# Two layers of an expert's network alternating on TensorE, product by product

## Chip, cores and metric

The kernel runs on one core of one Trainium2 chip. The metric is the device time of one execution in microseconds; the median of three runs of the kernel before is 582.44 us (581.80 to 582.77).

## What is computed

The input is 16 sequences of 512 rows with 128 features. Each row is normalized, goes through a state-space block and, beside it, through a mixture of eight experts of which two are taken per row; both results are added to the input.

```python
xn = layernorm(x)
# state-space block: phases from softplus, two cumulative sums along the sequence
phi = cumsum(omega_base * softplus((xn @ W_dt1 + b_dt1) @ W_dt2 + b_dt2))
content = (xn @ W_B + b_B) * xn
retrieved = (xn @ W_C + b_C) * (cumsum(content*cos(phi)) * cos(phi) + cumsum(content*sin(phi)) * sin(phi))
attn = retrieved @ W_out + b_out + D * xn
# mixture of experts, two of eight kept and their weights renormalized
probs = top2(softmax(xn @ Wg + bg))
h = gelu(xn @ W1[e] + b1[e])          # 128 -> 512, exact gelu
ffn = sum_e probs[:, e] * (h @ W2[e] + b2[e])   # 512 -> 128
out = x + attn + ffn
```

## The kernel before, in words

Up to about 290 us the kernel normalizes, gates, sorts the 8192 rows by their pair of experts into DRAM (`sorted_rows`) and computes the state-space block. The change touches the last stage, from there on: the experts.

The sorted rows are cut into 32 tiles of 256 rows (ST). A list of 91 items (N_ITEMS), computed on the chip, names for each item a tile and an expert. An item is two layers. Layer 1 multiplies the tile with the expert's W1 in four chunks of 128 hidden features (CH = 4); layer 2 multiplies the hidden values with W2 for two halves of 128 rows (HALF = 2), again over four chunks. Both use float16 pairs, a high and a low part, so that each product becomes three: high x high, high x low, low x high. Layer 1 is thus 12 products of 256 columns (L507 to L509), layer 2 24 products of 128 columns (L523 to L525, half 0 and then half 1, with the chunks inside).

The order of work on each engine is written out by hand, all loops over items unrolled:

- TensorE (PE): for each j, `layer1(j)`; every fourth j (j % 4 = 1, up to j = 53) `turn_group`, four transposes that turn the rows of the group of 512 that comes two groups later (L497); then `layer2(j - 2)`.
- ScalarE (ACT): `gelu(j)`, one instruction for each chunk (L677), where the first two wait for the first half of layer 1 and the last two for the second half (`l1_done`); then `hidden_high(j)`, the float16 high part of two chunks (L685); every fourth j `high` (L670) for a turned group.
- VectorE (DVE): `hidden(j)`, one high part (L990) and two low parts (L992, L995), each low part raising `hl_done`; every fourth j `keep_goes` (L980, L983) and `low` (L976) for a group; then `mix(j - 2)` (two instructions at L1004), which adds layer 2's result, weighted by the gate, to `mixed` and raises `mixed_done`.
- GpSimd (POOL): for each tile, behind `mixed_done` of an item some way ahead, two indirect DMAs that add `mixed` to the output (L377).

PSUM has eight banks: 0 and 1 for turned groups, 2 to 5 for layer 1 of an even and an odd item, 6 and 7 for layer 2 of an even and an odd item. Hidden values have three buffers (HR = 3).

Four waits on PE matter. `layer1(j)` waits for the group's low part (`xl_done`) and for the gelus of item j - 2 (`gelu_done`, L502). `layer2(j)` waits for the mix of item j - 2, whose PSUM bank it takes (`mixed_done` at least j - 1, L516), and for both low parts of its own hidden values (`hl_done`, L517). So in iteration j PE asks for the mix of item j - 4 and the hidden values of item j - 2, behind layer 1 of item j.

Of the kernel before, what the change touches and what calls it, by code (L numbers as in the profile page):

```python
# [27 lines left out]
P = 128  # L28
B, SEQ, D = 16, 512, 128
# [4 lines left out]
CH = FF // P  # L34
RANK = 32
ROW = D + 1 + E
HALF = 2
ST = HALF * P
S_TILES = TOK // ST
GT = 2  # L40
GROUP = GT * ST
GH = GT * HALF
N_GROUPS = TOK // GROUP
PAIRS = [(a, b) for a in range(E - 2) for b in (range(a + 1, E) if a % 2 == 0 else range(E - 1, a, -1))] + [(E - 2, E - 1)]
C = len(PAIRS)
N_ITEMS = K * S_TILES + C - 1
LATEST = C
XR = 4
HR = 3
# [8 lines left out]
def need(eng, sem, count):  # L58

    if isinstance(count, int) and count <= 0:  # L60
        return
    eng.wait_ge(sem, count)
# [16 lines left out]
def program(nc, x, W_B, b_B, W_C, b_C, W_dt1, b_dt1, W_dt2, b_dt2, omega, D_skip, W_out, b_out,  # L79
            W1, b1, W2, b2, Wg, bg, out):  # L80
    with ExitStack() as ctx:  # L81
        def sb(name, shape, dt=F32):
            return ctx.enter_context(nc.sbuf_tensor(name, shape, dt))
# [11 lines left out]
        ps = ctx.enter_context(nc.psum_tensor("ps", [P, 8, 512], F32))  # L95
# [7 lines left out]
        w1h, w1l = w1[:, 0:E * FF], w1[:, E * FF:]  # L103
        w2h = sb("w2h", [P, E * FF], F16)
        w2l = sb("w2l", [P, E * FF], F16)
# [80 lines left out]
        def cut(v, at, n, dt=F32):  # L186
# [16 lines left out]
        xh = cut(spent, at_spent, (S_TILES + 1) * ST, F16)  # L203
        xl = cut(spent, at_spent, (S_TILES + 1) * ST, F16)
        xs = [cut(heard, at, GH * ROW).rearrange("p (i c) -> p i c", i=GH) for _ in range(XR)]
        gel = [cut(heard, at, CH * ST).rearrange("p (c n) -> p c n", c=CH) for _ in range(2)]
        hh = [cut(heard, at, CH * ST, F16).rearrange("p (c n) -> p c n", c=CH) for _ in range(HR)]
        hl = [cut(heard, at, CH * ST, F16).rearrange("p (c n) -> p c n", c=CH) for _ in range(HR)]
# [35 lines left out]
        xt_done, xh_done, xl_done, l1_done, gelu_done, hh_act, hh_dve, hl_done, l2_done, mixed_done = (sem(n) for n in (  # L244
            "xt_done", "xh_done", "xl_done", "l1_done", "gelu_done", "hh_act", "hh_dve", "hl_done", "l2_done",
            "mixed_done"))
# [10 lines left out]
        def weight(w, w0, c):  # L257
            return w[:, c * P:(E - 1) * FF + (c + 1) * P][:, bass.ds(w0, P)]
# [124 lines left out]
        def _(pe):  # L383
# [35 lines left out]
            for i in range(4):  # L419
                part = slice(i * 512, min((i + 1) * 512, C * T))  # L420
                mm = nc.tensor.matmul(ps[:, i, 0:part.stop - part.start], ones16[:], classes[:, part],
                                      start=True, stop=True)
            mm.then_inc(counted, 1)
            for i in range(4):
                part = slice(i * 512, min((i + 1) * 512, C * T))
                mm = nc.tensor.matmul(ps[:, 4 + i, 0:part.stop - part.start], before[:], classes[:, part],
                                      start=True, stop=True)
# [20 lines left out]
            for g in range(U):  # L448
                mm = nc.tensor.transpose(ps[:, 5, g * P:(g + 1) * P],
                                         gates[:, g * 16:(g + 1) * 16, :].rearrange("p t e -> p (t e)"), ident[:])  # L450
# [46 lines left out]
                    mm = nc.tensor.transpose(ps[:, g % 2, s * P:(s + 1) * P], xs[g % XR][:, s, 0:D], ident[:])  # L497
                mm.then_inc(xt_done, 1)

            def layer1(j, w0, x0, halfway):  # L500
                pe.wait_ge(xl_done, min(j // (2 * GT) + 1, N_GROUPS))
                need(pe, gelu_done, CH * (j - 1))  # L502
                high, low = xh[:, bass.ds(x0, ST)], xl[:, bass.ds(x0, ST)]
                for c in range(CH):
                    o = ps[:, 2 + 2 * (j % 2) + c // 2, (c % 2) * ST:(c % 2 + 1) * ST]
                    hi, lo = weight(w1h, w0, c), weight(w1l, w0, c)
                    nc.tensor.matmul(o, hi, high, start=True, stop=False, skip_group_check=True)  # L507
                    nc.tensor.matmul(o, hi, low, start=False, stop=False, skip_group_check=True)  # L508
                    mm = nc.tensor.matmul(o, lo, high, start=False, stop=True, skip_group_check=True)  # L509
                    if c % 2 == 1:  # L510
                        mm.then_inc(l1_done, 1)
                    if c == 1:
                        halfway()

            def layer2(j, w0):
                need(pe, mixed_done, j - 1)  # L516
                pe.wait_ge(hl_done, 2 * (j + 1))  # L517
                his, los = ([weight(w, w0, c) for c in range(CH)] for w in (w2h, w2l))
                for h in range(HALF):
                    o = ps[:, 6 + j % 2, h * D:(h + 1) * D]  # L520
                    for c in range(CH):
                        a, b = (v[j % HR][:, c, h * P:(h + 1) * P] for v in (hh, hl))
                        nc.tensor.matmul(o, a, his[c], start=(c == 0), stop=False, skip_group_check=True)  # L523
                        nc.tensor.matmul(o, a, los[c], start=False, stop=False, skip_group_check=True)  # L524
                        mm = nc.tensor.matmul(o, b, his[c], start=False, stop=(c == CH - 1), skip_group_check=True)  # L525
                mm.then_inc(l2_done, 1)

            project(B // U - 1, U - 1)
            turn_group(0)
# [6 lines left out]
            columns = []  # L536

            def next_item():
                if len(columns) < N_ITEMS:
                    columns.append(item_values(pe, len(columns), 0, (E - 1) * FF, TOK))  # L540
            next_item()
            for j in range(N_ITEMS + 2):
                if j < N_ITEMS:
                    layer1(j, *columns[j], next_item)
                if j % (2 * GT) == 1 and j // (2 * GT) + 2 < N_GROUPS:
                    turn_group(j // (2 * GT) + 2)
                if j >= 2:
                    layer2(j - 2, columns[j - 2][0])

        @block.scalar  # L550
        def _(act):
# [502 lines left out]
```

## Time and profile before

| | |
|---|---|
| median of three runs | 582.44 us |
| profiled execution | 581.87 us, span of the core 579.9 us |
| PE matmuls busy | 471.5 us, 81% of the span, 3871 instructions |
| VectorE busy | 490.1 us, 85% |
| ScalarE busy | 373.3 us, 64% |
| GpSimd busy | 215.6 us, 37% |
| mean granted clock of TensorE | 0.926 |

Times in the profile are microseconds from the span's start. A busy PE means that a matmul is under way by a modelled end, and matmuls overlap; how fast they follow each other is seen from their starts alone. Line numbers (L507) are those of the kernel's file. A row of the timeline gives start, duration, engine, line, operation, output and inputs; merged rows carry a count behind the x.

### The profile page before, as it was taken

Reading aid. Unit: us, or ns where it says so; the run is one execution under the profiler, and the core shown is the slowest. Engines: PE = TensorE matmul, PEld = TensorE weight load, DVE = VectorE, ACT = ScalarE, POOL = GpSimd, SP = SyncE. Lnnn points to the kernel's source line nnn. Section 1 sums busy time; section 2 is a strip of 40 time slices with the busy share of each in tenths; the row PEclk is TensorE's granted clock in tenths of the full one; section 3 lists DMA queues with packets and bytes.
Section 4 is the critical chain, followed back from the end, with each engine's and each line's share of the span. In section 5 each row is a group of like instructions: output and inputs, shape, how many; then the busy total and the mean of one; then the engine's idle time right before and its main releaser. Section 6 shows DMA issues by size and latency. Waiting matters only on the chain. (4 is left out here: it accounts for less than half of the span.)

```text
span 579.9 us, 13586 instructions
## 1 busy us (share of the span) xinstructions
PE 471.5 (81%) x3871; PEld 347.2 (60%) x3872; DVE 490.1 (85%) x988; ACT 373.3 (64%) x701; POOL 215.6 (37%) x224
## 2 busy tenths in 40 slices
PE   0379902347669999999599999999999999999991
PEld 0379900011124544455378888888888888888881
DVE  5699779999999999999478888888888878788881
ACT  0248856349843333333289888888888888888880
POOL 1774400387777710000000000025545455454554
PEclk9999999555577999999789999999999999999997
DMA  8900000011112210000320010012322222222222
GB/s 269 315 27 1 1 1 0 10 36 52 54 48 85 86 51 36 36 36 36 117 58 21 22 42 22 21 31 40 45 24 24 27 21 24 25 24 25 21 25 23
DMA packets 24300, 27.00 MB, mean 47 GB/s; under 512 B 3952, under 2 KB 17072, under 8 KB 24240
## 3 DMA queue, kind: packets, MB, share of 16 engines
q0 software_dynamic: 11264, 8.69, 10.6%
q1 hardware_dynamic: 11104, 17.14, 9.2%
q8 instruction: 35, 0.57, 0.4%
q10 hardware_dynamic: 1872, 0.39, 0.3%
q14 instruction: 25, 0.20, 0.1%
HBM read 13.33 MB, written 12.88 MB: 45 GB/s over the span
## 5 line engine op out<-in xcount | busy, mean ns | idle before, releaser
L377 POOL DMA_INDIRECT out<-shared,goes x64 | 100.4, 1569 | 269.4 <-DVE shared L1004 256.0
L677 ACT ACTIVATE xnT<-ps,b1T,scl 128x256 f32<-128x256 f32 x364 | 176.1, 565 | 37.2 <-PE ps L509 36.3
L523 PE MATMUL ps<-w2h,xnT 128*128 x728 | 139.8, 218 | 1.1 <-DVE shared L1004 1.1
L525 PE MATMUL ps<-w2h,xnT 128*128 x728 | 137.9, 218 | 0.0
L524 PE MATMUL ps<-w2l,xnT 128*128 x728 | 137.7, 218 | 0.1
L507 PE MATMUL ps<-row,w 128*128 x364 | 100.7, 277 | 1.4 <-DVE row L976 0.6
L508 PE MATMUL ps<-row,w 128*128 x364 | 99.9, 275 | 0.0
L509 PE MATMUL ps<-row,w 128*128 x364 | 99.8, 274 | 0.0
L365 POOL DMA_INDIRECT sorted_rows<-row,pos x64 | 76.1, 1189 | 51.5 <-issue 51.5
L990 DVE TENSOR_SCALAR xnT<-xnT,scl 128x512 f16<-128x512 f32 x91 | 44.9, 494 | 41.6 <-ACT xnT L677 40.2
L524 PEld LDWEIGHTS ps<-w2l,xnT 128*128 128x128 f16 x728 | 70.3, 97 | 6.7 <-issue 0.3
L523 PEld LDWEIGHTS ps<-w2h,xnT 128*128 128x128 f16 x728 | 70.2, 96 | 6.5 <-issue 1.4
L992 DVE SCALAR_TENSOR_TENSOR xnT<-xnT,scl 128x512 f16<-128x512 f32 x91 | 68.4, 751 | 4.3
L525 PEld LDWEIGHTS ps<-w2h,xnT 128*128 128x128 f16 x728 | 70.5, 97 | 0.0
L995 DVE SCALAR_TENSOR_TENSOR xnT<-xnT,scl 128x512 f16<-128x512 f32 x91 | 67.8, 745 | 0.0
L685 ACT ACTIVATE xnT<-xnT,scl 128x512 f16<-128x512 f32 x91 | 66.6, 732 | 0.0
L1004 DVE SCALAR_TENSOR_TENSOR shared<-ps,xnT,shared 128x128 f32 x182 | 54.8, 343 | 1.5 <-PE ps L525 1.2
L655 ACT COPY acc<-ps 128x512 f32 (+1 forms) x16 | 9.4, 585 | 64.7 <-PE ps L476 64.7
L507 PEld LDWEIGHTS ps<-row,w 128*128 x364 | 35.4, 97 | 26.0 <-issue 20.4
L441 PE MATMUL ps<-xnT,wdt 128*128 (+1 forms) x32 | 30.7, 1068 | 18.9 <-ACT xnT L620 15.7
L476 PEld LDWEIGHTS ps<-wO,lnz 128*128 128x128 f32 x128 | 31.2, 327 | 21.1 <-DVE lnz L959 21.0
L476 PE MATMUL ps<-wO,lnz 128*128 128x128 f32 x128 | 34.1, 412 | 8.5 <-DVE lnz L959 8.5
(186 smaller groups left out, 800.1 us busy)
## 6 DMA issues: line engine op xcount, KB each, us to landing
xnT<-sorted_rows SPq DMA_DIRECT2D x16, 274.0 KB, 3.0
acc<-in_L_attn_x SPq DMA_DIRECT2D x4, 1024.0 KB, 8.4
out<-acc SPq DMA_DIRECT2D x16, 256.0 KB, 2.0
shared<-in_L_ffn_W SPq DMA_DIRECT2D x1, 2048.0 KB, 9.1
sorted_rows<-row,pos POOLq DMA_INDIRECT x64, 2.5
out<-shared,goes POOLq DMA_INDIRECT x64, 3.3
b2diag<-in_L_ffn_b SPq DMA_DIRECT2D x16, 4.0 KB
wB<-in_L_attn_W_B ACTq DMA_DIRECT2D x1, 64.0 KB, 6.6
```

What stands on the lines that cost most here:

```text
L365: nc.gpsimd.indirect_dma_start(sorted_rows, bass.IndirectOffsetOnAxis(ap=pos[:, t:t + 1].bitcast(U32), axis=0), row[:, t, :], None, bounds ...
L377: nc.gpsimd.indirect_dma_start(out, bass.IndirectOffsetOnAxis(ap=goes[:, i // GT, s % GH:s % GH + 1].bitcast(U32), axis=0), mixed[:, s * D ...
L507: nc.tensor.matmul(o, hi, high, start=True, stop=False, skip_group_check=True)
L508: nc.tensor.matmul(o, hi, low, start=False, stop=False, skip_group_check=True)
L509: mm = nc.tensor.matmul(o, lo, high, start=False, stop=True, skip_group_check=True)
L523: nc.tensor.matmul(o, a, his[c], start=(c == 0), stop=False, skip_group_check=True)
L524: nc.tensor.matmul(o, a, los[c], start=False, stop=False, skip_group_check=True)
L525: mm = nc.tensor.matmul(o, b, his[c], start=False, stop=(c == CH - 1), skip_group_check=True)
L677: nc.scalar.activation(gel[j % 2][:, c, :], ps[:, 2 + 2 * (j % 2) + c // 2, (c % 2) * ST:(c % 2 + 1) * ST], ACT.Gelu, bias=b1T[:, bass.ds( ...
L685: nc.scalar.activation(hh[j % HR][:, 0:2, :].rearrange("p c n -> p (c n)"), gel[j % 2][:, 0:2, :].rearrange("p c n -> p (c n)"), ACT.Copy, ...
L992: V.scalar_tensor_tensor(out=b[:, first, :], in0=g[:, first, :], scalar=scl[:, 3:4], in1=a[:, first, :], op0=ALU.mult, op1=ALU.subtract).t ...
L995: V.scalar_tensor_tensor(out=b[:, last, :], in0=g[:, last, :], scalar=scl[:, 3:4], in1=a[:, last, :], op0=ALU.mult, op1=ALU.subtract).then ...
```

## The change

`layer1` and `layer2` become one function, `layers(n, m)` with m = n - 2. It first makes all waits of both: low part of the rows, gelus of item n - 2, mix of item n - 4, hidden values of item n - 2. Then, for each of the four chunks, the three layer-1 products of item n and the three layer-2 products of half 0 of item n - 2 are issued alternately, one each. `next_item` stays between the second and the third chunk. The 12 products of half 1 follow as a block and raise `l2_done`. `turn_group` now comes before `layers` in its iteration, where it stood between layer 1 and layer 2. The other engines' code is as before. In the last two iterations there is no layer 1, in the first two no layer 2.

```diff
-            def layer1(j, w0, x0, halfway):
-                pe.wait_ge(xl_done, min(j // (2 * GT) + 1, N_GROUPS))
-                need(pe, gelu_done, CH * (j - 1))
...
-            def layer2(j, w0):
-                need(pe, mixed_done, j - 1)
-                pe.wait_ge(hl_done, 2 * (j + 1))
...
+            def layers(n, m):
+                one, two = n < N_ITEMS, m >= 0
+                if one:
+                    w0, x0 = columns[n]
+                    pe.wait_ge(xl_done, min(n // (2 * GT) + 1, N_GROUPS))
+                    need(pe, gelu_done, CH * (n - 1))
+                    high, low = xh[:, bass.ds(x0, ST)], xl[:, bass.ds(x0, ST)]
+                if two:
+                    v0 = columns[m][0]
+                    need(pe, mixed_done, m - 1)
+                    pe.wait_ge(hl_done, 2 * (m + 1))
+                    his, los = ([weight(w, v0, c) for c in range(CH)] for w in (w2h, w2l))
                 for c in range(CH):
...
+                    if one:
+                        nc.tensor.matmul(o, hi, high, start=True, stop=False, skip_group_check=True)
+                    if two:
+                        nc.tensor.matmul(y, a, his[c], start=(c == 0), stop=False, skip_group_check=True)
+                    if one:
+                        nc.tensor.matmul(o, hi, low, start=False, stop=False, skip_group_check=True)
+                    if two:
+                        nc.tensor.matmul(y, a, los[c], start=False, stop=False, skip_group_check=True)
+                    if one:
+                        mm = nc.tensor.matmul(o, lo, high, start=False, stop=True, skip_group_check=True)
+                        if c % 2 == 1:
+                            mm.then_inc(l1_done, 1)
+                    if two:
+                        nc.tensor.matmul(y, b, his[c], start=False, stop=(c == CH - 1), skip_group_check=True)
                     if c == 1:
-                        halfway()
...
+                        next_item()
+                if two:
                     for c in range(CH):
...
+                        y = ps[:, 6 + m % 2, D:2 * D]
+                        a, b = (v[m % HR][:, c, P:2 * P] for v in (hh, hl))
...
+                    mm.then_inc(l2_done, 1)
...
             for j in range(N_ITEMS + 2):
-                if j < N_ITEMS:
-                    layer1(j, *columns[j], next_item)
                 if j % (2 * GT) == 1 and j // (2 * GT) + 2 < N_GROUPS:
                     turn_group(j // (2 * GT) + 2)
-                if j >= 2:
-                    layer2(j - 2, columns[j - 2][0])
+                layers(j, j - 2)
```

## Rows read from the trace of the kernel before

**Rows 1.** Windows by engine over the experts' stage; columns named in its first line.

```profile
core 0: us, PE busy (x) PEld busy (x) DVE busy (x) ACT busy (x) POOL busy (x), PEclk, DMA share, GB/s
320.00:560.00 240.00, 239.48 (x2901) 202.74 (x2898) 201.08 (x433) 206.70 (x408) 91.14 (x58) 1.00 0.22 28
```

**Rows 2.** Timeline of PE, first layer-1 products of items 5, 57 and 90.

```profile
303.55 0.27 PE L507 MATMUL ps<-row,w 128*128 x1
...
461.62 0.27 PE L507 MATMUL ps<-row,w 128*128 x1
...
561.09 0.27 PE L507 MATMUL ps<-row,w 128*128 x1
```

**Rows 3.** Timeline of PE, item 64: layer 1, then layer 2 of item 62.

```profile
482.79 0.27 PE L507 MATMUL ps<-row,w 128*128 x1
...
483.33 0.27 PE L509 MATMUL ps<-row,w 128*128 x1
...
483.53 0.28 PE L507 MATMUL ps<-row,w 128*128 x1
...
484.19 0.22 PE L523 MATMUL ps<-w2h,xnT 128*128 x1
...
484.36 0.22 PE L523 MATMUL ps<-w2h,xnT 128*128 x1
...
484.49 0.22 PE L524 MATMUL ps<-w2l,xnT 128*128 x1
...
485.72 0.27 PE L507 MATMUL ps<-row,w 128*128 x1
```

**Rows 4.** Timeline of PE, a turn, the layer 2 behind it, the next layer 1.

```profile
402.24 0.60 PE L497 MATMUL ps<-ident,xnT 128*128 128x128 f32 x4
402.67 0.22 PE L523 MATMUL ps<-w2h,xnT 128*128 x1
...
404.01 0.27 PE L507 MATMUL ps<-row,w 128*128 x1
```

**Rows 5.** Timeline of ScalarE and of VectorE for item 64.

```profile
483.79 1.93 ACT L677 ACTIVATE xnT<-ps,b1T,scl 128x256 f32<-128x256 f32 x4 [0.48 <-PE ps L509]
485.60 0.73 ACT L685 ACTIVATE xnT<-xnT,scl 128x512 f16<-128x512 f32 x1
...
485.82 0.49 DVE L990 TENSOR_SCALAR xnT<-xnT,scl 128x512 f16<-128x512 f32 x1 [0.55 <-ACT xnT L677]
486.36 0.75 DVE L992 SCALAR_TENSOR_TENSOR xnT<-xnT,scl 128x512 f16<-128x512 f32 x1
487.03 0.75 DVE L995 SCALAR_TENSOR_TENSOR xnT<-xnT,scl 128x512 f16<-128x512 f32 x1
487.69 0.61 DVE L1004 SCALAR_TENSOR_TENSOR shared<-ps,xnT,shared 128x128 f32 x2
```

**Rows 6.** Timeline of VectorE in an iteration with a group's low part.

```profile
405.07 0.75 DVE L995 SCALAR_TENSOR_TENSOR xnT<-xnT,scl 128x512 f16<-128x512 f32 x1
...
406.55 0.60 DVE L1004 SCALAR_TENSOR_TENSOR shared<-ps,xnT,shared 128x128 f32 x2
```

**Rows 7.** Timeline at the end: VectorE's last hidden and mix 88, PE's last layer 2.

```profile
565.33 0.75 DVE L995 SCALAR_TENSOR_TENSOR xnT<-xnT,scl 128x512 f16<-128x512 f32 x1
566.00 0.60 DVE L1004 SCALAR_TENSOR_TENSOR shared<-ps,xnT,shared 128x128 f32 x2
...
566.73 0.21 PE L523 MATMUL ps<-w2h,xnT 128*128 x1 [1.13 <-DVE shared L1004]
```

**Rows 8.** Timeline of PE in layer 1 of item 2; VectorE, hidden of item 0.

```profile
295.05 0.27 PE L509 MATMUL ps<-row,w 128*128 x1
295.54 0.28 PE L507 MATMUL ps<-row,w 128*128 x1 [0.22 <-issue]
...
295.21 0.74 DVE L995 SCALAR_TENSOR_TENSOR xnT<-xnT,scl 128x512 f16<-128x512 f32 x1
```

**Rows 9.** Timeline of PE, first layer-1 products of the stage.

```profile
290.01 0.39 PE L507 MATMUL ps<-row,w 128*128 x1 [0.64 <-DVE row L976]
...
290.83 0.42 PE L508 MATMUL ps<-row,w 128*128 x1
```

More of the change, by code:

```diff
@@ L498, in turn_group @@
                 mm.then_inc(xt_done, 1)
-            def layer1(j, w0, x0, halfway):
-                pe.wait_ge(xl_done, min(j // (2 * GT) + 1, N_GROUPS))
-                need(pe, gelu_done, CH * (j - 1))
-                high, low = xh[:, bass.ds(x0, ST)], xl[:, bass.ds(x0, ST)]
-                for c in range(CH):
[L505 to L511, printed above, removed]
-                    if c == 1:
-                        halfway()
@@ L515, in layer2 @@
-            def layer2(j, w0):
-                need(pe, mixed_done, j - 1)
-                pe.wait_ge(hl_done, 2 * (j + 1))
-                his, los = ([weight(w, w0, c) for c in range(CH)] for w in (w2h, w2l))
-                for h in range(HALF):
-                    o = ps[:, 6 + j % 2, h * D:(h + 1) * D]
-                    for c in range(CH):
[L522 to L526, printed above, removed]
+            def layers(n, m):
[10 more added lines that the diff above has]
+                    his, los = ([weight(w, v0, c) for c in range(CH)] for w in (w2h, w2l))
+                for c in range(CH):
+                    if one:
+                        o = ps[:, 2 + 2 * (n % 2) + c // 2, (c % 2) * ST:(c % 2 + 1) * ST]
+                        hi, lo = weight(w1h, w0, c), weight(w1l, w0, c)
+                    if two:
+                        y = ps[:, 6 + m % 2, 0:D]
+                        a, b = (v[m % HR][:, c, 0:P] for v in (hh, hl))
+                    if one:
[6 more added lines that the diff above has]
+                        nc.tensor.matmul(y, a, los[c], start=False, stop=False, skip_group_check=True)
+                    if one:
+                        mm = nc.tensor.matmul(o, lo, high, start=False, stop=True, skip_group_check=True)
[3 more added lines that the diff above has]
+                        nc.tensor.matmul(y, b, his[c], start=False, stop=(c == CH - 1), skip_group_check=True)
+                    if c == 1:
+                        next_item()
+                if two:
+                    for c in range(CH):
+                        y = ps[:, 6 + m % 2, D:2 * D]
+                        a, b = (v[m % HR][:, c, P:2 * P] for v in (hh, hl))
+                        nc.tensor.matmul(y, a, his[c], start=(c == 0), stop=False, skip_group_check=True)
+                        nc.tensor.matmul(y, a, los[c], start=False, stop=False, skip_group_check=True)
+                        mm = nc.tensor.matmul(y, b, his[c], start=False, stop=(c == CH - 1), skip_group_check=True)
+                    mm.then_inc(l2_done, 1)
```

## The prediction

> **What bounds the kernel now.** I read the windows by engine first. In the stage that the change touches TensorE looks full: 239.5 us busy of 240 at a granted clock of 1.00, while VectorE and ScalarE have 201 and 207 [rows 1]. Since a matmul's end is modelled, I then went to the starts of single products in the timeline. One item (number 64) has 12 products of layer 1, 0.11 us from one to the next with one hole of 0.20 in the middle, 1.40 us in all, and 24 products of layer 2 in 1.53 us, of which the first half holds holes (0.13 instead of 0.056) [rows 3]. Behind a turn the same 24 products take 402.67 to 404.01, 1.34 us: 0.056 each [rows 4]. So the array needs 12 x 0.109 + 24 x 0.056 = 2.65 us per item. It gets less: from item 57 to item 90 there are 33 items in 561.09 - 461.62 = 99.47 us, 3.014 each; from item 5 to item 57 there are 13 groups of four items with a turn in each, 158.07 us, 12.16 a group [rows 2]. Four items without a turn would be 12.06. A turn puts 0.43 us of work on the array (402.24 to 402.67) [rows 4] and costs only 0.10. The reader is to see that the array isn't the limit. [...]
> [...]
>
> [...]
>
> **The change, part by part.** (1) Products: none is added or removed, and each keeps its shape. In the block of item n they now run L1, L2, L1, L2, L1, L2 for each of four chunks: 3 x 0.109 + 3 x 0.056 = 0.495 us of array; the second half of layer 2 follows, 0.67. Crossing from one kind to the other costs nothing extra today (484.19 follows its predecessor by 0.11; 485.72 by 0.06) [rows 3]. (2) Register work: 17 register instructions and one load per item, as before; spread among longer products, so the holes of layer 2 could close: 1.53 - 1.34 = 0.19 us per item, if the sequencer had time to spare. (3) The turn moves ahead of the block. It has no new wait that ends late, and it runs while the block waits. (4) The waits. This decides. Layer 2 of item n-2 waits for hl_done of n-2 and, for its PSUM bank, for the mix of item n-4. Today both are asked for behind all of layer 1 of n; now ahead of its first product. On VectorE the mix of n-4 stands behind hidden(n-2). Nobody waits on it today except at the very end, where a row shows the gate: hl_done of the last item is there at 565.33 + 0.75 = 566.08, the mix before it ends at 566.00 + 0.60 = 566.60, and PE's first product comes at 566.73, 0.13 later [rows 7]. Behind the waiting instruction on PE is everything: layer 1 of n, which ScalarE needs, which VectorE needs. So a loop closes over two blocks: block n, gelu n, hidden n, mix n-2, block n+2.
>
> **Length of the loop.** From the block's first product to the last layer-1 product of chunk 3: on the array alone 3 x 0.495 + 0.33 = 1.815, plus today's hole of 0.09 is 1.905. ScalarE starts 0.46 after such a product (483.33 to 483.79), four gelus take 1.81 to the start of hidden_high (485.60), so two take 0.905; from there to the first low part 0.76 (486.36), 0.67 and 0.66 to the mix (487.69), 0.61 for it: 2.70 from hidden_high to 488.30 [rows 5]; 0.13 to PE. Sum: 1.905 + 0.46 + 0.905 + 2.70 + 0.13 = 6.10 for two blocks, 3.05 an item. Today that mix ends 488.30 - 482.79 = 5.51 after the block's start and is asked for at twice 3.01 plus 1.40: 1.9 us of slack, all of which goes.
> But each block now starts right behind a wait, with nothing decoded ahead, so the sequencer's time counts instead of the array's. From the first to that last product it has 22 products, 8 additions, 8 combined instructions and the load: 22 x 0.02 + 8 x 0.08 + 8 x 0.12 + 0.38 = 2.42, against 1.905. One more wait and a combined instruction instead of an addition lie between release and first product: 0.06. The loop is then 6.10 + 0.515 + 0.06 = 6.68, 3.34 an item. In every fourth item VectorE has the gates and the low part of a group between hidden and mix: 406.55 - 405.07 = 1.48 where it is 0.66 otherwise, 0.82 more [rows 6, 5]. It lies on the loop of the odd items: 2 x 6.68 + 0.82 = 14.18 per group of four, which the even items follow through PE's order. A block itself needs 2.42 + 0.165 + 0.67 = 3.26 cold, about 0.4 less with a lead, 0.44 more with a turn, so two blocks are below 6.68. ScalarE's own work per item (1.81 + 0.73) and VectorE's (0.54 + 0.67 + 0.66 + 0.61, once in four 0.82 more) [rows 5, 6] stay below too.
>
> **Sum.** Start: hl_done of item 0 comes at 295.21 + 0.74 = 295.95 [rows 8], so block 2 starts 0.19 later, at 296.14, block 4 at 302.82, block 5 a block and a turn (3.70) later at 306.5, instead of 303.55: +3.0. Items 5 to 57: 13 x (14.18 - 12.16) = +26.3. Items 57 to 90: 33 x (3.34 - 3.014) = +10.8. The mix behind block 90 gates the last stores: 6.68 - 0.19 = 6.49 after its start instead of 5.51, +1.0. Together +41. The profiled execution took 581.87 us (span 579.9), 0.57 under the median of 582.44: 581.87 + 41.1 = 623.0, and beside the median 623.5. I predict 623.
> Lower end, if register work costs the blocks nothing: loop 6.10, 13 x (13.02 - 12.16) + 33 x 0.036 + 1.8 + 0.5 = +14.7, 597. Upper end, load 0.47 and 0.2 instead of 0.06 at the start: loop 6.91, 13 x 2.48 + 33 x 0.44 + 3.2 + 1.2 = +51, 634.
>
> **Rivals.**
> (a) The gate alone: the holes vanish among the longer products, the loop is 6.10 to 6.3: 594 to 606. For it: holes in layer 1 today are only at the load. Against: a turn is nearly free today, so the sequencer is full. 15%.
> (b) Faster: the holes close (0.19 each in the 75 items that aren't behind a turn, 14 us) and the wait at the block's head is met in time: 568. It needs the mix to end within 2 x 2.8 = 5.6 us of a block's start; today's 5.51 would do, but layer 1 itself is stretched by the three layer-2 products per chunk, 0.5 us or more. 6%.
> (c) No change: sequencer-bound at 3.01 before and after, the gate just met because some link of my loop overlaps more than I think: 580 to 584. It turns at a loop of 6.03. 5%.
> (d) The granted clock falls. [...] After the change PE waits once per block. [...] Against it: the waits are some 0.3 us, and the array still works 2.65 of 3.4 us. 7%.
> [...] In this trace it stays at 1.00 through the stage [rows 1], with holes inside the items but no waits.
>
> **How the numbers follow.** My case (gate plus sequencer, 607 to 634) has 67%. A range of 603 to 636 holds it, part of (a), and leaves out some 2 in 10. A difference of 0.2% (1.2 us) is about what a measurement of this kernel can tell. Slower: mine, (a) and (d), 89%; same 5%; faster 6%.
>
> **What would show it.** In the profile after: PE's first layer-1 product of nearly every block waits for VectorE's mix line (about 0.1 to 0.4 us each), none does today. Block starts two apart are 6.7 us, 7.5 over an item with a group's low part. The last layer-1 product comes about 2.4 us after the first; at 1.9 it is rival (a). ScalarE waits for PE inside an item, between its second and third gelu, by about 0.6 us. Busy times of VectorE and ScalarE stay. The clock row stays at 1.00 or (d) is true. I am wrong if block starts are 3.0 us apart with the mix ending before PE asks, or if the load of the item's numbers turns out to cost a block nothing when it starts cold.

## The result, and the profile after

The changed kernel takes 638.0 us (636.54 to 638.42) against 582.12 beside it: a ratio of 1.0972, 95% interval 1.0955 to 1.0989, 56 us slower. I had forecast 623, 603 to 636. The direction was right, and so was the kind of mechanism (a wait that closes a loop over two blocks); the price was a quarter too low, and the time lies outside the range. The profile is of the fastest of the four executions, 636.54 us.

The page of the profile after, its first parts (busy time, slices, granted clock):

```profile
span 634.5 us, 13587 instructions
PE 481.1 (76%) x3872; PEld 345.9 (55%) x3872; DVE 490.1 (77%) x988; ACT 381.6 (60%) x701; POOL 214.9 (34%) x224
PE   0489603377599999967888888888888888888882
PEclk9999999985789999988999999999998999999997
```

The work is the same: VectorE is busy 490.1 us in both, the count of matmuls is the same but for one record. The windows over the experts' stage:

```profile
320.00:560.00 240.00, 204.66 (x2394) 167.03 (x2394) 166.32 (x362) 176.71 (x339) 66.94 (x43) 0.99 0.17 23
```

In [rows 1] the same 240 us held 2901 matmuls, now 2394: TensorE, VectorE and ScalarE all do less per microsecond, and none of them is full. That is the look of a loop of waits. The waits of PE from 300 to 634 us (line waited for: us in total, times, longest):

```profile
PE ps L520 <- issue: 22.0, 67, 0.5
PE ps L520 <- DVE shared L1017: 16.9, 22, 1.4
PE ps L520 <- ACT xnT L690: 4.1, 10, 0.8
```

L520 is the first layer-1 product of each chunk, L1017 the mix. "issue" is time in which PE waited for nothing that the profile shows. Such waits did not exist before: the view of PE's waits from 320 to 560 us was empty, and behind that there is only the wait at the very end of [rows 7]. The timeline of PE for items 63 and 64, then the start of 65:

```profile
520.17 0.28 PE L520 MATMUL ps<-row,w 128*128 x1 [0.24 <-ACT xnT L690]
520.29 0.22 PE L522 MATMUL ps<-w2h,xnT 128*128 x1
...
520.82 0.27 PE L520 MATMUL ps<-row,w 128*128 x1
...
521.93 0.28 PE L520 MATMUL ps<-row,w 128*128 x1 [0.38 <-issue]
...
522.78 0.28 PE L528 MATMUL ps<-row,w 128*128 x1
...
523.62 0.27 PE L520 MATMUL ps<-row,w 128*128 x1
...
525.02 0.28 PE L520 MATMUL ps<-row,w 128*128 x1 [0.25 <-issue]
...
525.88 0.27 PE L528 MATMUL ps<-row,w 128*128 x1
...
527.26 0.28 PE L520 MATMUL ps<-row,w 128*128 x1 [0.38 <-DVE shared L1017]
```

and of the other two engines, the links of the loop:

```profile
519.20 0.60 DVE L1017 SCALAR_TENSOR_TENSOR shared<-ps,xnT,shared 128x128 f32 x2
...
521.68 1.02 ACT L690 ACTIVATE xnT<-ps,b1T,scl 128x256 f32<-128x256 f32 x2 [0.70 <-PE ps L528]
523.20 1.02 ACT L690 ACTIVATE xnT<-ps,b1T,scl 128x256 f32<-128x256 f32 x2 [0.50 <-PE ps L528]
524.11 0.72 ACT L698 ACTIVATE xnT<-xnT,scl 128x512 f16<-128x512 f32 x1
...
524.98 0.73 DVE L1005 SCALAR_TENSOR_TENSOR xnT<-xnT,scl 128x512 f16<-128x512 f32 x1
525.63 0.74 DVE L1008 SCALAR_TENSOR_TENSOR xnT<-xnT,scl 128x512 f16<-128x512 f32 x1
526.30 0.59 DVE L1017 SCALAR_TENSOR_TENSOR shared<-ps,xnT,shared 128x128 f32 x2
```

The loop can be read off. Block 63 starts at 520.17; its last layer-1 product stands at 522.78, 2.61 later (before, by [rows 3], 484.19 - 0.11 - 482.79 = 1.29); the third gelu starts at 523.20, hidden_high at 524.11, the mix ends at 526.30 + 0.59 = 526.89, block 65 starts at 527.26, 0.37 behind it. 7.09 for two blocks. On the array only the odd blocks start right behind the mix here. The even block 64 follows 63 directly (523.62, 0.05 behind the last product of layer 2) and is quicker: its last layer-1 product comes after 2.26. It then gives its successor, which must wait, the time back.

The trace also records what PE's sequencer handles apart from the products (PEldq in the views by source line: line, instruction, count, ns, first and last start). Between the end of the mix at 526.89 and the first product of block 65 at 527.26 stand

```profile
L62 PEldq EVENT_SEMAPHORE  x1: 51/51/51, 526.9 to 526.9; - x1
L510 PEldq EVENT_SEMAPHORE  x1: 51/51/51, 527.0 to 527.0; - x1
L520 PEldq FUSED_REGOPS  x1: 60/60/60, 527.1 to 527.1; - x1
```

The first is the wait for the mix, recorded 0.04 us after the mix ends. The second holds two waits (gelus and hidden values), and the combined register instruction ahead of the first product carries the fourth (rows' low part). They start 0.11 us apart. In 26 of the 33 blocks from 58 to 90 the record of the wait for the mix stands within 0.06 us of the mix's end, so the sequencer is held in most even blocks too; there the array still has work and hides it.

Blocks 0, 5, 57 and 90 start at

```profile
288.65 0.39 PE L520 MATMUL ps<-row,w 128*128 x1 [0.64 <-DVE row L989]
...
305.69 0.27 PE L520 MATMUL ps<-row,w 128*128 x1
...
499.11 0.28 PE L520 MATMUL ps<-row,w 128*128 x1 [0.30 <-ACT xnT L690]
...
615.45 0.27 PE L520 MATMUL ps<-row,w 128*128 x1
```

so that 13 groups of four take 193.42 us, 14.88 each, and the last 33 items 116.34, 3.525 each (before: 12.16 and 3.014). Against [rows 2] the 54.7 us between the two spans are: 2.1 up to block 5, 35.4 in the groups, 16.9 in the last 33 items, 0.3 behind block 90. The stage itself starts 1.4 us earlier than before (288.65 against 290.01 in [rows 9]), ahead of anything that the change touches.

One thing in this trace stands out. Around 478 to 482 us the granted clock is down for once:

```profile
474.00:478.00 4.00, 2.65 (x33) 2.08 (x31) 4.00 (x11) 2.42 (x5) 1.54 (x1) 1.00 0.40 41
478.00:482.00 4.00, 3.62 (x29) 3.12 (x28) 0.91 (x3) 2.59 (x5) 2.39 (x2) 0.59 0.17 15
```

and layer-1 products with a layer-2 product between, 0.17 us apart otherwise, are 0.32 apart and 0.42 long. From 478.7 to 482.1 us the granted clock is 0.50, and 1.00 on both sides. Ahead of the dip PE had 2.65 us of matmuls in 4. It makes the step from block 51 to 52 4.72 us where the same step of other groups takes 3.43. Part of that comes back, as the next two blocks don't wait for the mix: blocks 51 to 55 take 15.37 us (476.75 to 492.12) where groups near by take 14.9. Rival (d) came true for 3.4 us, at a price of about 0.5.

### The profile page after: what moved, and what is told of

Its sections match the earlier page's. It is cut to its first block and busy times, and to the rows that moved or that the text cites. A ratio compares the mean times of both kernels' runs of the same rounds, so it can differ in the third digit from the quotient of the medians.

```text
span 634.5 us, 13587 instructions
## 1 busy us (share of the span) xinstructions
PE 481.1 (76%) x3872; PEld 345.9 (55%) x3872; DVE 490.1 (77%) x988; ACT 381.6 (60%) x701; POOL 214.9 (34%) x224
## 5 line engine op out<-in xcount | busy, mean ns | idle before, releaser
L690 ACT ACTIVATE xnT<-ps,b1T,scl 128x256 f32<-128x256 f32 x364 | 185.1, 561 | 84.9 <-PE ps L528 56.1
L520 PE MATMUL ps<-row,w 128*128 x364 | 101.1, 278 | 47.8 <-issue 22.4
L522 PE MATMUL ps<-w2h,xnT 128*128 x364 | 79.8, 219 | 1.3 <-DVE shared L1017 1.3
L526 PE MATMUL ps<-w2l,xnT 128*128 x364 | 79.9, 220 | 0.0
L532 PE MATMUL ps<-w2h,xnT 128*128 x364 | 79.9, 219 | 0.0
L520 PEld LDWEIGHTS ps<-row,w 128*128 x364 | 35.5, 98 | 77.8 <-issue 74.9
L541 PE MATMUL ps<-w2h,xnT 128*128 x364 | 66.2, 220 | 0.0
L539 PE MATMUL ps<-w2h,xnT 128*128 x364 | 66.2, 220 | 0.0
L540 PE MATMUL ps<-w2l,xnT 128*128 x364 | 66.2, 220 | 0.0
L698 ACT ACTIVATE xnT<-xnT,scl 128x512 f16<-128x512 f32 x91 | 65.2, 716 | 0.0
L1017 DVE SCALAR_TENSOR_TENSOR shared<-ps,xnT,shared 128x128 f32 x182 | 54.7, 342 | 1.5 <-PE ps L541 1.2
L528 PEld LDWEIGHTS ps<-row,w 128*128 x364 | 35.3, 97 | 15.3 <-issue 1.0
```

Source lines behind the costliest of these rows:

```text
L522: nc.tensor.matmul(y, a, his[c], start=(c == 0), stop=False, skip_group_check=True)
L526: nc.tensor.matmul(y, a, los[c], start=False, stop=False, skip_group_check=True)
L532: nc.tensor.matmul(y, b, his[c], start=False, stop=(c == CH - 1), skip_group_check=True)
L539: nc.tensor.matmul(y, a, his[c], start=(c == 0), stop=False, skip_group_check=True)
L690: nc.scalar.activation(gel[j % 2][:, c, :], ps[:, 2 + 2 * (j % 2) + c // 2, (c % 2) * ST:(c % 2 + 1) * ST], ACT.Gelu, bias=b1T[:, bass.ds( ...
```

## The experiments

In all of them a block is one iteration of PE's loop, a group is four items with a turn, counted from block 5 to 57, and us per item is counted from block 57 to 90.

| | groups | per item | time | ratio to before, 95% |
|---|---|---|---|---|
| before | 12.16 | 3.014 | 581 to 582 | |
| changed | 14.88 | 3.525 | 638.0 | 1.0972 [1.0955, 1.0989] |
| e1_waits_first | 13.37 | 3.164 | 604.9 | 1.0398 [1.0376, 1.0419] |
| e2_mix_first | 12.90 | 3.242 | 599.9 | 1.0322 [1.0303, 1.0342] |
| e3_load_late | 13.67 | 3.223 | 611.8 | 1.0527 [1.0510, 1.0545] |
| e4_chunk_outer | 12.05 | 2.983 | 578.9 | 0.9961 [0.9945, 0.9977] |
| e5_mix_first_load_late | 12.32 | 3.063 | 585.7 | 1.0076 [1.0062, 1.0090] |
| e6_before_load_late | 12.28 | 3.023 | 583.1 | 1.0031 [1.0021, 1.0040] |
| e7_fixed_w2 | 11.04 | 2.650 | 555.0 | 0.9544 [0.9524, 0.9565] |
| e8_after_fixed_w2 | 13.90 | 3.253 | 615.4 | 1.0594 [1.0578, 1.0610] |
| e9_one_start | 12.04 | 2.983 | 579.3 | 0.9963 [0.9951, 0.9975] |
| e10_l2_leads | 15.20 | 3.558 | 642.3 | 1.1044 [1.1027, 1.1061] |
| e11_mix_wait_last | 14.37 | 3.447 | 627.8 | 1.0792 [1.0768, 1.0816] |
| e12_lean_waits | 11.79 | 2.881 | 571.7 | 0.9825 [0.9806, 0.9843] |

### The waits alone, on the kernel before

```diff
             def layer1(j, w0, x0, halfway):
                 pe.wait_ge(xl_done, min(j // (2 * GT) + 1, N_GROUPS))
                 need(pe, gelu_done, CH * (j - 1))
+                if j >= 2:
+                    need(pe, mixed_done, j - 3)
+                    pe.wait_ge(hl_done, 2 * (j - 1))
```

> The kernel before with one part of the change alone: layer 1 and layer 2 stay blocks of 12 and 24 products, but layer 2's two waits (mix of item n-4, hidden values of item n-2) are also made ahead of layer 1 of item n. Theory (the wait at the head of the block closes a loop over two blocks, and alternating lengthens that loop): the loop here is shorter than in the changed kernel because layer 1 runs in one piece: its last product about 1.8 us after the block's start instead of 2.6, then 0.46 + 0.905 + 2.70 + 0.37 = 6.2 us for two blocks, 3.1 an item against 3.5 in the changed kernel and 3.01 before; with a group's low part 13.4 per four items against 14.9 and 12.16. Time near 602, half way or less. Rival (the alternation of the products itself costs TensorE, the waits don't matter): 582, no change. Rival (the waits are all of it): 638.

604.9 us, where I had expected 602. The timeline of a block that starts behind the mix (31), first and third layer-1 product of the chunks:

```profile
393.35 0.28 PE L510 MATMUL ps<-row,w 128*128 x1
...
394.60 0.28 PE L510 MATMUL ps<-row,w 128*128 x1 [0.35 <-issue]
...
395.16 0.27 PE L512 MATMUL ps<-row,w 128*128 x1
```

The last product comes after 1.81, and a group takes 13.37: as expected. So the early waits alone make 23 of the 56 us. The rest comes with the alternation, which stretches the way to the last layer-1 product. (The turn keeps its old place here. In the last 33 items, which have no turn, the step is 3.164 against 3.525 all the same.) In these last items the blocks' first products come 0.5 to 1.0 us after the mix, and an item still takes 0.15 more than before. Two things are new there. The two early waits add one instruction to the sequencer's stream (L505, 89 records), some 0.11 us by the spacing seen in block 65 above. And in 13 of these 33 blocks the sequencer's record of the early wait stands within 0.06 us of the end of the mix (block 64: the mix ends at 501.65, the record stands at 501.68, the first product at 502.32), so it was held there although the array shows no hole. How the 0.15 divides between the two is open. I hadn't priced a wait that is already satisfied; that came back below.

### VectorE's order, on the changed kernel

```diff
             for j in range(N_ITEMS + 2):
                 place = item_values(dve, j - 2, 1, TOK, S_TILES * E) if j >= 2 else None
+                if j >= 2:
+                    mix(j - 2, *place)
                 if j < N_ITEMS:
                     hidden(j)
...
-                if j >= 2:
-                    mix(j - 2, *place)
```

> The changed kernel with one thing moved on VectorE: the mix of item j-2 ahead of the hidden values of item j, so that PE's wait for a free PSUM bank no longer ends behind them. Theory: the wait that ends last is then hl_done, 0.52 us earlier (mix start and 0.61 instead of the low part's own end), and the group's low part leaves the loop. The loop is 7.0 - 0.5 = 6.5 us, but a cold and a warm block of PE take 3.57 + 3.0, so about 6.6 for two blocks; groups of four near 13.4 instead of 14.9. Time near 611. Rival (TensorE or its sequencer alone sets the 3.5 us per item, VectorE's order doesn't matter): 638.

599.9 us, 38 less than the changed kernel, where I had expected 27. (2 of the 38 lie behind block 90, where the last mix no longer stands behind the last hidden values.) Not a product, an address or a wait was taken away; only what the wait for the PSUM bank ends behind. This shows that the gate on the mix carries most of the loss. It gains more than I expected in the groups (12.90 instead of 13.4), where the low part had stood inside the loop. The gate that is left shows in the timeline, the last low part of item 63 on VectorE and the first product of block 65 on PE:

```profile
498.66 0.75 DVE L1008 SCALAR_TENSOR_TENSOR xnT<-xnT,scl 128x512 f16<-128x512 f32 x1
...
499.82 0.27 PE L520 MATMUL ps<-row,w 128*128 x1
```

hl_done is there at 499.41, while the array is still at work on block 64; block 65 follows that without a hole, but the sequencer could not get ahead of it. The chunks of block 65 show it, 0.65 from the first to the second as in a block that waits, instead of 0.50. The mix, which ends over 2 us ahead of the block, is out of it.

### The register load, on the changed kernel

```diff
-                    if c == 1:
-                        next_item()
+                if not two:
+                    next_item()
                 if two:
                     for c in range(CH):
...
                         mm = nc.tensor.matmul(y, b, his[c], start=False, stop=(c == CH - 1), skip_group_check=True)
+                        if c == 0:
+                            next_item()
```

> The changed kernel with the register load of the next item's numbers moved from between chunk 1 and chunk 2 into the block of layer 2's second half. Theory (behind a wait the sequencer has nothing decoded ahead, so the load lies bare on the loop, 1.07 us between chunks instead of 0.52): the last layer-1 product comes at 2.1 instead of 2.6 us, the loop is 6.5, groups of four near 13.9. Time near 618. Rival (the hole between the chunks is something else, or the load costs the same wherever it stands): 638, with the hole of 0.5 us still between chunks 1 and 2 or between the blocks.

611.8 us, 26 less; expected were 20. The timeline of block 66, first product of chunks 0, 1 and 2 and the last layer-1 product:

```profile
512.57 0.28 PE L520 MATMUL ps<-row,w 128*128 x1
...
513.29 0.27 PE L520 MATMUL ps<-row,w 128*128 x1
...
513.79 0.27 PE L520 MATMUL ps<-row,w 128*128 x1
...
514.61 0.27 PE L528 MATMUL ps<-row,w 128*128 x1
```

Chunks 1 and 2 are 0.50 apart, the array's own pace, with no hole left; the last layer-1 product comes after 2.04 instead of 2.61. So the load costs a waiting block 0.6 us. I had put 0.38, by the longest hole in the trace before. The price itself stood in that trace, in the sequencer's records by source line (ns, shortest, median, longest of 91):

```profile
L251 PEldq TENSOR_LOAD <-items x91: 532/536/723, 288.4 to 558.2; - x91
```

Every load takes the sequencer 0.54 us there, though the array shows a hole of 0.09 for it in [rows 3].

### The sequencer, on the kernel before

Layer 2's loops exchanged, so that two additions fall on six products:

```diff
-                for h in range(HALF):
-                    o = ps[:, 6 + j % 2, h * D:(h + 1) * D]
-                    for c in range(CH):
+                for c in range(CH):
+                    for h in range(HALF):
+                        o = ps[:, 6 + j % 2, h * D:(h + 1) * D]
```

> The kernel before with layer 2's loops exchanged: chunks outside, halves inside, so that the two additions of a chunk are spread over six products instead of three. Theory (PE's sequencer is busy nearly all the time in the kernel before, 3.01 us per item): the holes in layer 2 (0.19 us per item) close, but the time reappears as longer holes at the load of the item's numbers; 582, within 1. Rival (only the local pace of additions is too high, on average the sequencer has time to spare): 14 us less, 568.

578.9 us, 0.4% faster; the time before, measured beside it, is 580.96, so 2 us came back where I had expected at most 1. (The second half's start flag now falls between the sums of the first half in the same bank, which changes those sums, at the output by a relative 0.0225; the work is the same.) The timeline of block 64, first products of the second and third chunk of layer 1, of layer 2, of block 65:

```profile
480.90 0.27 PE L507 MATMUL ps<-row,w 128*128 x1
481.49 0.28 PE L507 MATMUL ps<-row,w 128*128 x1
...
482.16 0.22 PE L523 MATMUL ps<-w2h,xnT 128*128 x1
...
483.50 0.27 PE L507 MATMUL ps<-row,w 128*128 x1
```

Layer 2 is down to its 1.34 us (1.53 in [rows 3]), and the hole at the load has grown from 0.09 to 0.26 (0.59 between the chunks instead of 0.33). Most of the time came back in another place, as a full sequencer requires. The rival's 568 is far off.

The load moved into layer 2's second half:

```diff
-                    if c == 1:
-                        halfway()
...
                         mm = nc.tensor.matmul(o, b, his[c], start=False, stop=(c == CH - 1), skip_group_check=True)
+                        if h == 1 and c == 0:
+                            next_item()
...
                 if j >= 2:
                     layer2(j - 2, columns[j - 2][0])
+                else:
+                    next_item()
```

> The kernel before with the register load of the next item's numbers moved from the middle of layer 1 into the second half of layer 2. Theory (the load occupies the sequencer for some 0.4 to 0.5 us wherever it stands, and the sequencer is busy all the time): the hole in layer 1 closes, the lead of layer 2's second half is used up instead, time 582 within 2. Rival (the load is a delay that work already decoded can cover): the hole of 0.1 us per item goes, 9 us less, 573.

583.1 us, 0.3% slower than before, within what I expected. Layer 1 has no hole any more (four chunks 0.33 apart), and layer 2 has one of 0.34 behind the load:

```profile
485.79 0.22 PE L521 MATMUL ps<-w2h,xnT 128*128 x1
...
486.30 0.22 PE L521 MATMUL ps<-w2h,xnT 128*128 x1 [0.18 <-issue]
...
486.46 0.22 PE L521 MATMUL ps<-w2h,xnT 128*128 x1
```

(0.51 between chunks that are 0.17 apart otherwise). The load keeps the sequencer busy wherever it stands (0.54 us in its record, here as before).

Layer 2's weights always from the first expert, which leaves out the choice of the expert there and with it the eight additions per item:

```diff
             def layer2(j, w0):
+                w0 = 0
                 need(pe, mixed_done, j - 1)
```

> The kernel before with layer 2's weights always taken from the first expert, so that its eight address additions per item fall away (the choice of the expert in layer 2 is left out; products, shapes and waits are the same). Theory (the sequencer sets 3.01 us per item, an addition costs 0.08): its work falls by 0.64 to 2.37 us, the array's 2.65 us and a small hole at the load are left, 2.7 per item and 11.2 per group: 582 - 33 x 0.31 - 13 x 0.95 = 559. Rival (the array and the waits set the pace, holes are by the way): 575 or more.

555.0 us, where I had expected 559. The timeline of block 64, three of its four chunks, and the start of block 65:

```profile
465.21 0.27 PE L507 MATMUL ps<-row,w 128*128 x1
...
465.54 0.27 PE L507 MATMUL ps<-row,w 128*128 x1
...
466.19 0.27 PE L507 MATMUL ps<-row,w 128*128 x1
...
467.86 0.27 PE L507 MATMUL ps<-row,w 128*128 x1
```

2.65 us per item, to the hundredth what the array needs, and 11.04 per group, four times 2.65 and a turn of 0.44. Even the hole at the load is gone. The products, loads of weights and waits between engines are those of before. This settles what bounded the kernel before: not the array but the register work ahead of its products.

### Both repairs together

The edits of the second and third experiment, on the changed kernel.

> The changed kernel with both repairs: the mix of item j-2 ahead of the hidden values of item j on VectorE, and the next item's numbers loaded inside layer 2's second half. Theory: the loop over two blocks is 2.0 + 0.46 + 0.905 + 2.18 + 0.37 = 5.9 us, under the sequencer's two times 3.01, so the loop no longer decides; what is left is the alternation itself with the sequencer's work unchanged: 3.0 to 3.05 us per item, 12.1 to 12.3 per group of four, time 581 to 586. Rival (alternating products of two shapes costs TensorE something of its own): 3.15 or more per item, over 592. Rival (alternation gives the holes of layer 2 back, 0.19 per item): 568.

585.7 us, 1.0076 [1.0062, 1.0090], 3.063 per item: within what I expected. Of 56 us lost, 52 came back without touching the alternation. What the alternation itself does is then seen best against the kernel before with the load at the same place (583.1): no gain, about 0.4% lost in all and 0.04 us (1.3%) per item. Not even that can be put down to the alternation alone, for the waits at the head aren't quite out of it: in 15 of the 33 blocks from 58 to 90 the sequencer's record of the wait for the hidden values stands within 0.06 us of their end. It does not give back the 0.19 us of holes in layer 2 and hardly costs the array anything. Both rivals fall.

### The additions, on the changed kernel

```diff
                 if two:
-                    v0 = columns[m][0]
+                    v0 = 0
```

The choice of the expert in layer 2 is left out again.

> The changed kernel with layer 2's weights always taken from the first expert, without the eight additions (the choice of the expert in layer 2 is left out). Theory (behind the wait the sequencer's work sets when the last layer-1 product comes): it comes no later than 2.35 instead of 2.6 us, limited by the array's 0.495 per chunk and the load; loop 6.7 instead of 7.0, 3.37 per item, groups 14.5: 13 x 0.4 + 33 x 0.15 = 10 us less, 628. Rival (only the array's pace and the gate set the loop): 638.

615.4 us, 23 less; expected were 10. A block that starts behind the mix has its last layer-1 product after 2.05 to 2.13 instead of 2.6, and one that doesn't mostly after 1.81, the array's 1.815. So the sequencer also sets the length of the loop, more than I had put. I take it that without the additions it gets ahead within a block and covers a part of the load too; no run tests that by itself. (This trace has one dip of the granted clock as well, to 0.50 from 452.1 to 455.4 us.)

### What the 0.37 us behind the mix are

The second layer's product first in each pair:

```diff
-                    if one:
-                        nc.tensor.matmul(o, hi, high, start=True, stop=False, skip_group_check=True)
                     if two:
                         nc.tensor.matmul(y, a, his[c], start=(c == 0), stop=False, skip_group_check=True)
+                    if one:
+                        nc.tensor.matmul(o, hi, high, start=True, stop=False, skip_group_check=True)
```

(and so for the other two pairs).

> The changed kernel with the two kinds of product exchanged in each pair: layer 2's goes first, so that behind the block's waits there is a plain addition instead of the combined instruction. Theory (of the 0.37 us between the end of the mix and the block's first product, 0.13 is the wait as in the last layer 2 of the kernel before, and the rest the combined instruction): the first product of a waiting block comes about 0.13 to 0.2 us after the mix, the first layer-1 product where it is now, about 0.37 to 0.45, and the loop over two blocks keeps its 7.0 us: 636 to 641. Rival (the 0.37 is a cost of four waits in a row): 0.37 again, and everything 0.1 later: 643.

642.3 us, the rival's figure. The mix and PE's first product, now a layer-2 product (L520):

```profile
524.86 0.60 DVE L1017 SCALAR_TENSOR_TENSOR shared<-ps,xnT,shared 128x128 f32 x2
...
525.80 0.22 PE L520 MATMUL ps<-w2h,xnT 128*128 x1 [0.37 <-ACT xnT L690]
```

The mix ends at 525.46, the first product comes 0.34 later, the first layer-1 product 0.48. My theory for it, that the combined instruction takes the time, fell. In this trace the granted clock is down to 0.50 three times, for some 3.4 us each (from 391.5, 422.2 and 483.7 us on), a small part of why it is slower than the changed kernel. The new theory: the wait for the mix is the first of the block's four in the order in which the sequencer takes them, and the other three come when it has ended (in block 65 of the changed kernel its record stands at 526.9, theirs at 527.0 and 527.1). One line moved puts it last:

```diff
                 one, two = n < N_ITEMS, m >= 0
+                if two:
+                    need(pe, mixed_done, m - 1)
...
-                    need(pe, mixed_done, m - 1)
                     pe.wait_ge(hl_done, 2 * (m + 1))
```

> [...] The exchanged pair kept 0.35 us from the end of the mix to the first product, so the combined instruction is not what I missed. Theory: once the mix is there, the sequencer still has three waits to decode, some 0.07 us each; with the mix last the first product comes 0.15 to 0.2 us after it instead of 0.37, the loop over two blocks is 6.8 instead of 7.0: 13 x 0.2 to 0.4 + 33 x 0.1 = 6 to 8 us less, 631. Rival (0.37 is the price of any start behind a wait in this kernel, in whatever order): 638.

627.8 us, 10 less, where I had expected 6 to 8. Blocks behind the mix start 0.16 after it:

```profile
512.74 0.59 DVE L1018 SCALAR_TENSOR_TENSOR shared<-ps,xnT,shared 128x128 f32 x2
...
513.49 0.28 PE L521 MATMUL ps<-row,w 128*128 x1 [0.21 <-DVE shared L1018]
```

The three waits that stood behind the one for the mix cost 0.21 us. I had divided that by three, 0.07 each. The sequencer's records say otherwise: behind the wait for the mix the changed kernel has two instructions, as one carries two of the waits (block 65 above), so it is 0.21 for two instructions, 0.10 to 0.11 each. In block 63 here the records show two waiting instructions, at 512.3 and 512.9, ahead of the mix's end at 513.33, and behind that end only the combined register instruction at 513.4, which now carries the wait for the mix. (The two profiled executions are 8.7 us apart, 636.54 and 627.86; some 0.5 of that is the changed kernel's dip of the clock, which this trace doesn't have.)

### A version that beats both

The exchanged loops, with the start flag once for the bank:

```diff
-                        nc.tensor.matmul(o, a, his[c], start=(c == 0), stop=False, skip_group_check=True)
+                        nc.tensor.matmul(o, a, his[c], start=(c == h == 0), stop=False, skip_group_check=True)
```

> The kernel before with layer 2's chunks outside and its halves inside, and the flag that starts a sum in the bank given once, at the first product, instead of once for each half. Theory: as with the exchanged loops before (2.98 us per item, 12.05 per group): 579, some 2 us less than before, since the sequencer has next to nothing to spare. Rival (where the flag stands matters for the pace): 581 or more.

579.3 us, 0.9963 [0.9951, 0.9975], as expected. And on top of it, one wait dropped where an earlier one covers it:

```diff
-                pe.wait_ge(xl_done, min(j // (2 * GT) + 1, N_GROUPS))
+                if j % (2 * GT) == 0 and j // (2 * GT) < N_GROUPS:
+                    pe.wait_ge(xl_done, j // (2 * GT) + 1)
```

> The kernel with the exchanged loops of layer 2 and one start flag (579.3), and PE's wait for a group's low part made only in the first item of a group instead of in every item. Theory (the sequencer sets the pace, and a wait that is long satisfied costs it some 0.07 us to 0.1): three items in four save that, 2.98 becomes 2.91 to 2.93 per item where a group's end is far and less elsewhere; from item 57 on all items save it. 68 to 85 items x 0.07 = 5 us less, 574. Rival (a satisfied wait costs nothing): 579.

571.7 us, 0.9825 [0.9806, 0.9843], where I had expected 574. First products of blocks 57 and 90:

```profile
456.01 0.27 PE L508 MATMUL ps<-row,w 128*128 x1
...
551.07 0.27 PE L508 MATMUL ps<-row,w 128*128 x1
```

95.06 us for 33 items, 2.881 each where it was 2.983: the dropped wait, which is one waiting instruction less (L62 has 43 records on PE's sequencer where e9 has 117), cost the sequencer 0.10 us. In the groups, where three items in four lose it, it is 0.25 per group, 0.08 each. The kernel is 1.7% below the kernel before, by taking work from the sequencer rather than by reordering products.

## Why the prediction was right and where it failed

**What bounds the kernel before**: right. I took the holes and the nearly free turn for a full sequencer; without the additions (e7) the item falls to the array's 2.65 us, and spreading them (e4, 0.4% won) or moving the load (e6) for the most part only moves the holes.

**Products and their alternation** at no cost: nearly so, 0.4% between e5 and e6, with waits at the head of the block still in it. **Register work** spread over longer products gives nothing back: right, as e5 shows.

**The waits**: right in kind. (The prediction has layer 2 stall at its fourth product; by the trace before it is the fifth, 484.49 in [rows 3]. Nothing hangs on it.) The gate on the mix is what the blocks start behind, it closes a loop over two blocks, the group's low part lies on it (e2 takes both away and brings 38 us), and alternating stretches it (e1 against the changed kernel: 33 of the 56 us).

**The length of the loop** is the step that failed, by two terms of its sum. I had 6.68 us; it is 7.05 (twice 3.525).
- The first to the last layer-1 product of a waiting block: I put 2.42, with 0.38 for the register load; it is 2.61, and e3 shows 0.6 for the load. The longest hole before was no measure of it, since a lead hides a part; the sequencer's own record (0.54 us for every load, median) was in the same trace, and I hadn't asked for it. With 0.57 for the load in place of 0.38 my other prices give 2.61. The 0.47 that was left over in my own account stood nearer, and I had kept it for the upper end.
- From the end of the mix to the first product: I put 0.13 + 0.06; it is 0.37. The row I took it from has two waits, with the mix as the last of them; the changed block has four, with the mix as the first, so that two more instructions of the sequencer, 0.21 us by e11, follow when the mix is there. e11 brings it to 0.16.

With the two, 0.19 + 0.18 more, the loop is 7.05 and a group 14.92 (14.88 measured). That makes 13 x 2.76 + 33 x 0.51 = 52.7 us where I had 37.1. My bound of 6.91 for the loop was below the truth, so the range ended at 636.

**Start and end.** Up to block 5 I had put 3.0 us and it is 2.1, but that is luck: the stage began 1.4 us earlier in this trace. From its first product, block 5 comes 17.04 us later (288.65 to 305.69), where my figures have 16.5 (290.0 to 306.5), so the start was put too low by 0.5. The end was put too high by 0.7 (1.0 against 0.3). Both hid a little of the miss. **Rival (a)**, the gate alone, fell: the sequencer's part (e3, e8) is worth 23 to 26 us. **Rivals (b) and (c)** fell. **Rival (d)**, the clock: the one dip, 3.4 us at a granted clock of 0.50, worth about 0.5 us; the kernel before has none in this stage (1.00 from 300 to 566 us).

## What to carry to other kernels

A wait belonged right ahead of the first instruction that needs it here: merging the two streams on PE also merged their waits at the head of the block, and what stood between them as slack (1.9 us) is gone; the early waits alone make 23 of the 56 us (e1). Before merging, write the loop that the moved wait closes, link by link, and price a block that starts behind a wait with everything its sequencer must decode (2.61 us to the last layer-1 product in block 63), not with the array's time (1.815). Take these prices from the sequencer's own records, not from holes on the array: for the load the records have 0.54 us where [rows 3] show a hole of 0.09. Where an engine shows small holes ahead of its register work, count register instructions, loads and waits per item first; dropping one redundant wait (579.3 to 571.7 us, e12) was worth more here than another order of the products (2 us, e4).

## What was not expected

- A satisfied wait that needs an instruction of its own cost PE's sequencer about 0.1 us here (0.21 for two in e11, 0.08 to 0.10 for one in e12). Two of a block's four waits share one instruction (L510 in block 65), so the count of waits in the program's text is not the count of instructions.
- The load of the item's numbers into registers cost PE's sequencer 0.6 us in a block without a lead (e3; 0.54 in its own record), though in the kernel before it shows as a hole of 0.09 to 0.38 on the array.
- The order of the four waits ahead of a block's first product matters: with the one that ends last as the last to be decoded, a block behind the mix starts 0.16 us after it, with that one as the first 0.37 (e11 and the changed kernel).
- The granted clock dipped to 0.50 for some 3.4 us once in the changed kernel, once in e8 and three times in e10; ahead of the changed kernel's dip PE had 2.65 us of matmuls in 4. What sets it off is open.
